# Mixer's last unit: TensorE sums the eight squared tiles against a column of ones, GpSimd forms the rest parts of the gated values

### What does this kernel compute?

```python
g = y * jax.nn.silu(gate)                       # gated values, 8 groups of 1024 columns
gg = g.reshape(b, s, G, INTER // G)
var = jnp.mean(gg * gg, axis=-1, keepdims=True)
gg = gg * jax.lax.rsqrt(var + EPS)
out = gg.reshape(b, s, INTER) * norm_w
return jnp.einsum('bsi,oi->bso', out, out_proj_w)
```

### What does the change do?

In the last unit (q == Q - 1) TensorE no longer waits for the tree: it multiplies each of the eight squared tiles by the column of ones and accumulates them in the same bank. VectorE makes no tree and no rest part there; GpSimd makes the rest parts, after its other work of the chunk and, in the last chunk, ahead of the inverse root of the norm's third group (`n1.root(pool, 2)`). The other 15 units are as before.

```diff
@@ TensorE, finish(q, c) @@
-            pe.wait_ge(tree, 3 * n + 3)
+            if q == Q - 1:
+                pe.wait_ge(sq_s, n + 1)
+            else:
+                pe.wait_ge(tree, 3 * n + 3)
             pe.wait_ge(cbm, min(n + 3, BT_ * (q + 1)))
             if n:
                 pe.wait_ge(var_s, n)
-            pe.matmul(score_bank[:, P:P + 1], sgT[:, q % 2, 0, chunk(c)], ones[:, 0:1],
-                      start=True, stop=True).then_inc(ss_mm, 1)
-            pe.wait_ge(u_low, n + 1)
+            squares = GT if q == Q - 1 else 1
+            for t in range(squares):
+                last = pe.matmul(score_bank[:, P:P + 1], sgT[:, q % 2, t, chunk(c)], ones[:, 0:1],
+                                 start=(t == 0), stop=(t == squares - 1))
+            last.then_inc(ss_mm, 1)
+            if q == Q - 1:
+                pe.wait_ge(skipped, (GT - 1) * Q + c + 1)
+            else:
+                pe.wait_ge(u_low, n + 1)
@@ GpSimd @@
+        def rest_of_last(c):
+
+            pool.wait_ge(u_high, BT_ * (Q - 1) + c + 1)
+            pool.tensor_tensor(ul[:, :, :], uT[:, :, chunk(c)], plain(uh[:, :, :]), ALU.subtract).then_inc(skipped, 1)
...
+                if c and q < Q - 1:
+                    pool.wait_ge(tree, 3 * (BT_ * q + c))
                 if c:
-                    pool.wait_ge(tree, 3 * (BT_ * q + c))
                     low_part(gate_item(q + 1, 2 * c + 2))
...
                     if c == 0:
                         n1.sum_root(pool, 1)
+                    rest_of_last(c)
                     if c == last_chunk:
                         n1.root(pool, 2)
@@ VectorE @@
-                if c:
+                if c and q < Q - 1:
                     rest(q, c - 1)
                     square_tree(q, c - 1)
+                if c:
...
-                if q == Q - 1 and c == last_chunk:
-                    square_tree(q, c)
                 if c:
                     add(q, c - 1)
-                if c == last_chunk:
+                if c == last_chunk and q < Q - 1:
                     rest(q, c)
```

### What does the profiler show before the change?

The page is one execution under the profiler, slowest core; times in us unless marked ns, Lnnn a source line. Parts: engine busy times, 40 slices in busy tenths (PEclk is TensorE's granted clock), DMA queues, the critical chain, the costliest instruction groups (busy, mean ns, idle before and its releaser), DMA issues. The chain is left out here.

```text
span 2654.6 us, 37752 instructions
## 1 busy us (share of the span) xinstructions
PE 2536.9 (96%) x13167; PEld 2031.8 (77%) x13167; DVE 1962.5 (74%) x2856; ACT 1705.4 (64%) x3515; POOL 1252.1 (47%) x875
## 2 busy tenths in 40 slices
PE   6999999999999999999999997899989999999996
PEld 5787787787787787787787776688778888888884
DVE  4877877878878878878878879754476776676677
ACT  5767667667667667667668666899344555545553
POOL 2645545546546546546546644100443454434433
PEclk9999999999999999999999998999999999999998
DMA  5434334334334333333333432443101111001000
GB/s 173 119 102 138 101 112 132 101 117 128 110 118 124 114 117 123 115 115 120 120 114 114 127 121 96 126 118 94 53 22 40 40 40 40 17 25 40 17 1 32
DMA packets 168906, 244.05 MB, mean 92 GB/s; under 512 B 47632, under 2 KB 115344, under 8 KB 158352
## 3 DMA queue, kind: packets, MB, share of 16 engines
q1 hardware_dynamic: 168720, 241.65, 29.6%
HBM read 236.36 MB, written 5.24 MB: 91 GB/s over the span
## 5 line engine op out<-in xcount | busy, mean ns | idle before, releaser
L853 POOL TENSOR_TENSOR in_wl<-ring,in_wh 128x512 fp32r<-128x512 f32 x288 | 428.3, 1491 | 619.9 <-ACT in_wh L644 454.0
L92 PE MATMUL mb<-xh,in_wh 128*128 128x512 f32 x1152 | 478.7, 416 | 3.8 <-POOL in_wl L853 1.5
L955 DVE SCALAR_TENSOR_TENSOR tmp<-mb,cw,tmp 128x511 f32<-128x511 f32 (+2 forms) x480 | 357.3, 747 | 135.1 <-ACT tmp L768 123.1
L94 PE MATMUL mb<-xh,in_wl 128*128 128x512 f32 x1152 | 456.1, 396 | 0.0
L93 PE MATMUL mb<-xl,in_wh 128*128 128x512 f32 x1152 | 455.8, 396 | 0.0
L654 ACT ACTIVATE mix<-mix,msmall 128x128 f32<-128x128 f32 x1024 | 306.2, 388 | 33.5 <-DMA mix<-row_decays 33.3
L768 ACT ACTIVATE tmp<-mb,cw 128x512 f32<-128x512 f32 x160 | 124.4, 778 | 273.3 <-PE mb L94 273.3
L92 PEld LDWEIGHTS mb<-xh,in_wh 128*128 128x128 f32 x1152 | 217.8, 189 | 58.0 <-issue 14.4
L94 PEld LDWEIGHTS mb<-xh,in_wl 128*128 128x128 f32 x1152 | 216.9, 188 | 51.8
L93 PEld LDWEIGHTS mb<-xl,in_wh 128*128 128x128 f32 x1152 | 217.6, 189 | 46.8 <-issue 4.1
L1813 POOL TENSOR_TENSOR qk<-ra,rb 128x512 f32<-128x512 f32 x80 | 103.1, 1289 | 274.3 <-DVE rb L2120 274.3
(11 more groups left out here) (293 smaller groups left out, 6067.4 us busy)
## 6 DMA issues: line engine op xcount, KB each, us to landing
ring<-in_w_in SPq DMA_DIRECT2D x288, 256.0 KB, 3.8
mix<-row_decays SPq DMA_DIRECT2D x64, 1024.0 KB, 6.0
tmp<-exp_rows SPq DMA_DIRECT2D x96, 256.0 KB, 3.9
wraw<-in_w_out SPq DMA_DIRECT2D x64, 256.0 KB, 5.0
wqkv<-in_w_qkv SPq DMA_DIRECT2D x8, 1536.0 KB, 6.3
q<-in_codes SPq DMA_DIRECT2D x14, 768.0 KB, 6.7
am<-in_scales SPq DMA_DIRECT2D x28, 384.0 KB, 5.2
wo<-in_w_o SPq DMA_DIRECT2D x8, 1024.0 KB, 4.7
```

Of the source, the lines that this page charges most:

```text
L92: pe.matmul(out, lh, rh, start=start, stop=False)
L94: return pe.matmul(out, ll, rh, start=False, stop=stop)
L853: pool.tensor_tensor(wl[:, it % 2, :], ring[:, it % RING, :], plain(wh[:, it % 2, :]), ALU.subtract).then_inc(w_low, 1)
L955: ins = dve.scalar_tensor_tensor(out=tmp[:, n % TMP, a:], in0=step_bank[n % 4][:, 0:512 - a], scalar=cw[:, n, TAPS - 1 - a:TAPS - a], in1= ...
```

### How fast was the old version?

| | |
|---|---|
| time, median of 3 runs | 2665.63 us (2663.2 to 2667.73) |
| profiled execution | 2656.41 us, span 2654.6 us, granted TensorE clock 0.988 |
| busy over the span | PE 96%, DVE 74%, ACT 64%, POOL 47% |
| last unit, chunks and end, 1620 to 1677 us | DVE busy 52.7 of 57 us, PE 43.3, ACT 41.0, POOL 14.2 |
| granted clock, 1620 to 1640 / 1640 to 1677 / 1677 to 1692 us | 0.83 / 1.00 / 0.84 |
| VectorE: tree of three adds / rest part of a chunk | 1.47 to 1.48 / 1.22 us |
| GpSimd: inverse root of the third group of the norm (L1401) | 0.71 us, at 1664.18 us |
| first weight product of the feed-forward (L92, `pair`) | starts at 1677.26 us |

### Faster or slower?

The kernel needs nearly the same time, 0.14% more.

| | before | with the change |
|---|---|---|
| time, median of 20 runs | 2665.11 us (2662.8 to 2669.96) | 2668.52 us (2662.8 to 2674.87) |
| ratio to before, 95% interval | | 1.0014 (1.0007 to 1.0020) |
| profiled execution | 2656.41 us | 2671.58 us |

A forecast was written before the change was run, and what follows sets the result against it. The chain of waits was taken to run mostly through TensorE: +5.1 - 1.3 puts the last high part's end at 1670.8, VectorE's add comes +3.3 us later; sum +3 us, 2668.6 us, range 2661.5 to 2674.5.

The forecast's parts named there:

- a gain that was counted on: Last unit: of the 2.7 us VectorE sheds per chunk, about 1.3 us in all lies ahead of the last high part.
- The price of the square products: TensorE, last unit: seven more products, about 1.7 us per chunk, ahead of the projection in three chunks (+5.1), hidden in the fourth.
- The step that failed: Last unit: VectorE's scaling started 0.8 us after the state product ended; this lateness was counted in the 1.3 us gain.
- The last chunk: GpSimd's operation takes 1.91 us against VectorE's 1.22, the 0.7 us root behind it; VectorE's add starts near 1673.4, +3.3 us.
- Nothing later gives that back: After the feed-forward's weights and first product move from 1677.3 to about 1680.5, nothing recovers the delay; sum +3 us.
- The strongest way to the other side: Products run in TensorE's waits on VectorE, and 2.7 us less shortens VectorE's last queue: about 2661 us; over 0.2% faster, 0.11.

### Why was the prediction right in its time, and wrong in some of its steps?

The forecast was 2668.6 us, 3 us over the 2665.6 us of before; 2668.5 us was measured, 3.4 us over before (0.14%, 0.07 to 0.20%). The direction and the reason given for it held: work was moved from an engine with slack to the one that sets the end. The agreement to a tenth is chance, since a further loss of some 5 us was missed in the profiled execution, and a gain that was counted on did not come.

**The price of the square products held, at the higher clock.** Seven more products were to cost 1.7 us a chunk, on the chain in three chunks and hidden in the fourth. That was read from 16 passes with 128 moving columns (1.95 us); the 16 passes of the eight products, with one column, took 1.84 us. With only one product of the eight the loss was gone (ratio 1.0001, 0.9990 to 1.0013, against 1.0014). In the last chunk they were hidden: they ended at 1683.75 and GpSimd's rest part at 1685.61. In the profiled execution the set of chunk 2 took 3.58 us, because it ran at half the clock. The Trainium skill, page "TensorE: Matmul & The Clock Gate", section "LDWEIGHTS (loading the stationary operand)", has the time of a weight load go by its columns alone; by its formula 128 columns are an estimate of 107 ns. That a product with one moving column costs 115 ns a pass here at the higher clock (1.84 us / 16) agrees roughly.

**The step that failed: that VectorE's lighter queue brings the last scaling forward by 0.8 us.** VectorE's scaling of the state's part in the last chunk came 0.9 us later instead: 1.7 us behind the end of the state product (1666.34 - 1664.66), where it had been 0.8. Only the other part of the gain that was counted on came, TensorE's wait of 0.46 us for the tree, which is gone. The 2.7 us that VectorE shed per chunk turned into waiting for TensorE (2.77 us ahead of the add of chunk 1's projection). Then a 128x2 operation of VectorE, the variance of the norm's third group, was issued while GpSimd made the rest part, and ended only with it, after 1.71 us instead of 0.17; the scaling stood behind it, and TensorE stood still for 3.10 us. The prediction had priced GpSimd's operation by its length and not by whom it holds. The Trainium skill, page "SBUF — State Buffer", section "Who interferes with whom", says that VectorE's two-port modes and GpSimd share a pair of ports that one of them takes for a whole instruction, and names `tensor_scalar` among the operations that can enter them; the row agrees: the held operation is a `tensor_scalar`, and it ended within 0.02 us of GpSimd's.

**What the prediction did not have at all: the clock.** After those 3.10 us the granted clock fell from 1.00 to 0.50 and stayed there for about 10 us, through most of the diagonal product (3.04 us; 1.97 at the higher level), the squares (3.58 us; 1.84) and the first ten of the projection's 24 products. From the scaling of chunk 3 to the add of chunk 2's projection it took 15.84 us, and 10.65 before. In the kernel in which only the variance was moved behind the scaling it took 11.09 us, and that kernel had a ratio of 0.9998 (0.9988 to 1.0009).

**The main cause, then**, is the lengthening of TensorE's chain by two things that came with the change: 16 passes where 2 were, in each chunk, and one VectorE operation held by GpSimd's rest part, with the idle time and the half clock behind it. Taking away either brought the time back to that of before (ratio 1.0001 without seven of the eight products, 0.9998 with the variance moved); the second is the stronger evidence, as it leaves no work out and its interval meets that of the changed kernel only at the edge. Undoing half of the change did not: with the tree back on VectorE, and with the rest part back on VectorE, the ratio was 1.0014 both times (1.0003 to 1.0026 and 1.0000 to 1.0027). So the parts don't simply add up. With the rest part back on VectorE nothing is held ahead of the last scaling, but the square products stay and VectorE has the rest part again. With the tree back the held operation stays, and VectorE's tree, now beside GpSimd's rest parts and state decay, took 3.59 and 2.71 us in two chunks where it had taken 1.47; leaving that tree out, with one square product kept, took the median from 2664.52 to 2661.21 us. This account is argued from the traces: no run gave each part its own share, and the clock's share was never separated from the idle time ahead of it. Nor do the profiled executions show the loss of the two half-changes in its size: from VectorE's first diagonal add of the last unit to its last add of a projection they took 1.2 and 1.5 us longer than before, where the ratio says 3.7 us.

**The last chunk.** GpSimd's rest part was priced at 1.91 us by its other 128x1024 operation and took 2.36; VectorE took 1.22. From the end of the last high part to VectorE's normalizing add 2.6 us had been reckoned where 3.18 had been measured before; it took 3.21 us (1686.38 - 1683.17). From the start of the last high part to the last add were 11.10 us before and 11.13 after. So the last chunk neither lost nor won, where 0.5 us less had been reckoned. The Trainium skill, page "GPSIMD Engine Reference", section "Elementwise — side-by-side cycle accounting", has a float32 add of two tensors take 1.96 times as long on GpSimd as on VectorE; 2.36 / 1.22 = 1.93 agrees.

**A difference at the start that hides part of the loss in the profiled executions.** From VectorE's first diagonal add of the last unit to the scaling of chunk 2 the changed kernel took 20.4 us, the kernel before 22.95. In the profiled execution of before a 128x2 operation of VectorE in chunk 0 was held by GpSimd (its state decay, 1622.83 + 2.97 = 1625.80), TensorE stood still for 4.19 us, and the diagonal product and the product for the new state behind it ran at the lower clock (3.68 us against 1.97 for the first). Two rows of VectorE and TensorE before, with the state product ahead of them:

```profile
1620.72 2.02 PE L590 MATMUL mb<-CTt,state 128*128 128x128 f32 x16 [2.86 <-DVE uT L1216]
...
1623.95 1.86 DVE L1386 SCALAR_TENSOR_TENSOR n_var<-n_mv,n_rs 128x2 f32<-128x2 f32 x1
...
1627.16 3.68 PE L602 MATMUL mb<-mix,hs 128*64 128x128 f32 x32 [4.19 <-DVE tmp L1190]
```

and the same in the changed kernel:

```profile
1631.24 3.50 PE L599 MATMUL mb<-CTt,state 128*128 128x128 f32 x16 [2.85 <-DVE uT L1233]
...
1634.47 0.15 DVE L1401 SCALAR_TENSOR_TENSOR n_var<-n_mv,n_rs 128x2 f32<-128x2 f32 x1
```

That this gain comes from the change is not shown. The state decay waits for the state product. In this one execution that product ran at the higher clock (2.02 us) and ended ahead of the 128x2 operation; in all seven others it took 3.39 to 3.76 us and ended behind it, also in the kernel with the rest part back on VectorE, where GpSimd's order is that of before. What clock it gets is decided ahead of the changed work. So how often before has this clash isn't known, and the exact split of the 3.4 us stays open.

**"Nothing later gives that back"** held as far as it shows: behind the first product of the feed-forward both profiled executions took 976 to 977 us.

The strongest way to the other side, that the products run in TensorE's waits and VectorE's lighter queue shortens the end, to 2661 us, did not come: the products stand directly ahead of the projection, and in the kernel with three times as many of them the time rose by about 23 us more.

### What carries over to other kernels?

Before work is moved off the busiest engine, look at whether the chain of waits runs through that engine: here VectorE was busy for 52.7 of 57 us and late by only 0.8 us, so 2.7 us less of it per chunk became idle time. A long operation given to GpSimd has two prices, its own length and whatever short VectorE operation is issued while it runs; look in VectorE's queue for what stands right ahead of an operation that TensorE waits for, and put it behind. A product against a column of ones cost nearly as much here as one against 128 columns (1.84 and 1.95 us for 16 passes), so adding tiles on TensorE before they are reduced is dear where TensorE sets the end.

### What did the runs show that was not expected?

- The granted clock can fall without an idle gap: in the kernel with the squares three times over it went from 1.00 to 0.50 some 3 us into 48 one-column passes that ran back to back, and the set took 7.47 us where three sets at the higher clock would take 5.5 (3 x 1.84).
- A 128x2 operation of VectorE took 1.71 us beside GpSimd's 128x1024 subtraction and 0.17 us alone; in the kernel before, another took 1.86 us beside the state decay and 0.15 us alone.
- Where VectorE's 128x2048 product (3.53 us instead of 2.28) overlapped GpSimd's rest part, that part took 4.40 us instead of 2.36. The product took 3.53 to 3.60 us beside another 128x1024 operation of GpSimd as well, in the kernel before and in the changed one.
- Beside GpSimd's rest parts and state decay VectorE's tree of three adds took 3.59 and 2.71 us in two chunks, and 1.47 us alone.
